# One pass over the adjacency matrix reaches two row blocks further ahead, and pass two gets more buffers: a graph layer with layer norm on one core

### What is the reference?

```
deg = sum(adj, axis=1); d = deg ** -0.5, 0 where infinite
out = (d[:, None] * adj * d[None, :]) @ (x @ weight) + bias
result = layernorm(x + out)          # over the 128 features, eps 1e-5
```

### What was edited?

What it does, part by part:

- `LOOK`: a tile below the diagonal may be multiplied up to two steps before the step of its own row. Step i now loads and multiplies row i + 2's tiles and the tiles of column i - 1 of rows i and i + 1.
- `REACH` is 3 instead of 4 for rows 0 to 4: five more tiles are read twice.
- Second readings fill steps 14 and 15 up, and row 1 follows row 0 in pass two.
- Splitting begins at step 8 instead of 9.
- A split product makes its eight matmuls with tile_hi first, then the four with tile_lo. ACT may overwrite a tile_hi after the eight (`hi_multiplied`) and after DVE's subtraction.
- In pass two there are five tile_hi buffers instead of three (two tile buffers become tile_hi), rounding stands two products ahead, four rows have room for x_in and z instead of two, and the timetable of a row's end is wider (12 rounds instead of 9).

Counted from the lists that both versions build (products and tile loads in each step; 16 is pass two):

| step | 0-7 | 8 | 9 | 10 | 11 | 12 | 13 | 14 | 15 | 16 | all |
|---|---|---|---|---|---|---|---|---|---|---|---|
| products before | 53 | 13 | 14 | 14 | 15 | 16 | 17 | 18 | 19 | 77 | 256 |
| of them split | 0 | 0 | 12 | 12 | 13 | 14 | 15 | 16 | 17 | 77 | 176 |
| loads before | 128 | 16 | 17 | 16 | 16 | 16 | 16 | 16 | 16 | 72 | 329 |
| products now | 64 | 14 | 15 | 16 | 17 | 18 | 19 | 13 | 12 | 68 | 256 |
| of them split | 0 | 12 | 13 | 14 | 15 | 16 | 17 | 13 | 12 | 68 | 180 |
| loads now | 142 | 19 | 18 | 18 | 18 | 18 | 18 | 11 | 9 | 63 | 334 |

The diff, cut to its core:

```diff
     HI = 3
     HEAD, MID = 1, 6
-    SPLIT_FROM = 9
+    SPLIT_FROM = 8
     PLAIN = 2
-    AHEAD = 1
-    REACH = [4, 4, 4, 4, 4, 3, 3, 3, 3, 3, 3, 3, 3, 2, 1, 0]
+    AHEAD, AHEAD_SECOND = 1, 2
+    ROWS = 4
+    MORE_HI = 2
+    LOOK = [0,1,2,2,2,2,2,2,2,2,2,2,2,2,1,0]
+    REACH = [3,3,3,3,3,3,3,3,3,3,3,3,3,2,1,0]
...
     def row_of(turn):
-        return turn if turn < NT else 0 if turn == NT else TURNS - turn
+        return turn if turn < NT else turn - NT if turn < NT + 2 else TURNS + 1 - turn
...
+    def lower_step(row, col):
+
+        return min(i for i in range(col + 1, row + 1) if row <= i + LOOK[i])
+
+    second_left = list(second)
+
     def step(i):
 
-        lower = [("product", i, j) for j in range(i)] if i < NT else [("product", t, j) for t, j in second]
+        lower = [("product", row, j) for row in range(i, NT) for j in range(row) if lower_step(row, j) == i]
         ready = [item for item in lower if item[2] != i - 1]
+        while second_left and (i == NT or NT - 2 <= i and len(ready) < HEAD + MID):
+            now_ready = [p for p in second_left if p[1] < i - 1 or len(ready) >= HEAD + MID]
+            second_left.remove(now_ready[0])
+            ready.append(("product", *now_ready[0]))
+        lower = ready + [item for item in lower if item[2] == i - 1]
...
+    first_second = min(product_no[t, j] for what, t, j in plan[NT] if what == "product")
+    fetched = []
 
     def with_fetches(items):
 
@@ -111,12 +127,10 @@
         for what, t, j in items:
             if what == "product":
                 n = product_no[t, j]
-                if n < first_ahead:
-                    got.append(("fetch", t, j))
-                else:
-                    if n == first_ahead:
-                        got += [("fetch", *p) for p in products[n:n + AHEAD]]
-                    got += [("fetch", *p) for p in products[n + AHEAD:n + AHEAD + 1]]
+                ahead = 0 if n < first_ahead else AHEAD if n < first_second else AHEAD_SECOND
+                for p in products[len(fetched):n + ahead + 1]:
+                    fetched.append(p)
+                    got.append(("fetch", *p))
...
+    HI_SLOTS = list(range(HI)) + list(range(HI + OWN - MORE_HI, HI + OWN))
+
+    hi_of, hi_before, in_turn = [], [], list(range(HI))
+    for n, p in enumerate(split):
+        if product_no[p] == first_second:
+            in_turn = list(range(HI, HI + MORE_HI)) + in_turn
+        b = in_turn.pop(0)
+        in_turn.append(b)
+        hi_before.append(max((m for m in range(n) if hi_of[m] == b), default=None))
+        hi_of.append(b)
...
-    WHOLE, TURN_BACK, RESIDUAL, SQUARES, VARIANCE, SHIFT, STORE = 1, 2, 3, 5, 7, 8, 9
+    WHOLE, TURN_BACK, RESIDUAL, SQUARES, VARIANCE, SHIFT, STORE = 1, 3, 4, 6, 8, 10, 12
...
-        z = sums[:, 0:2 * TILE].rearrange("p (b i c) -> p b i c", b=2, c=C)
-        x_in = sums[:, 2 * TILE:4 * TILE].rearrange("p (b i c) -> p b i c", b=2, c=C)
+        rows_in_sums = sums[:, :].rearrange("p (b i c) -> p b i c", b=4, c=C)
+        z = [rows_in_sums[:, 0], rows_in_sums[:, 1], scaled[:, 2, 0], scaled[:, 3, 0]]
+        x_in = [rows_in_sums[:, 2], rows_in_sums[:, 3], scaled[:, 2, 1], scaled[:, 3, 1]]
...
-                if e >= 2:
-                    dve.wait_ge(y_stored[b], 16 * (e // 2))
-                    dve.wait_ge(variance_ready, e - 1)
+                if e >= ROWS:
+                    dve.wait_ge(y_stored[b], 16 * (e // ROWS))
+                    dve.wait_ge(variance_ready, e - ROWS + 1)
...
-                if n >= HI:
-                    wait_product(act, *split[n - HI])
-                elif n in lent_to:
-                    act.wait_ge(multiplied, lent_to[n])
-                nc.scalar.activation(tile_hi[n % HI][:, :], tile(t, j), ACT.Copy).then_inc(hi_ready, 1)
+                if hi_before[n] is not None:
+                    act.wait_ge(hi_multiplied, hi_before[n] + 1)
+                    act.wait_ge(lo_ready, hi_before[n] + 1)
+                elif HI_SLOTS[hi_of[n]] in lent_to:
+                    act.wait_ge(multiplied, lent_to[HI_SLOTS[hi_of[n]]])
+                nc.scalar.activation(tile_hi[hi_of[n]][:, :], tile(t, j), ACT.Copy).then_inc(hi_ready, 1)
...
+                        for row in range(2, ROWS):
+                            wait_product(act, NT - 1, row)
+                            load_rows(row)
...
-                    columns = slice(k * TILE, (k + 1) * TILE)
-                    nc.tensor.matmul(bank, lo, tile_hi[n % HI][:, columns], start=(first and k == 0), stop=False,
-                                     skip_group_check=again)
-                    nc.tensor.matmul(bank, hi, tile_hi[n % HI][:, columns], start=False, stop=False,
-                                     skip_group_check=again)
-                    if k == 0:
-                        pe.wait_ge(lo_ready, n + 1)
-                    mm = nc.tensor.matmul(bank, hi, tile_lo[slot][:, columns], start=False,
-                                          stop=(last and k == KB - 1), skip_group_check=again)
+                    moving = tile_hi[hi_of[n]][:, k * TILE:(k + 1) * TILE]
+                    nc.tensor.matmul(bank, lo, moving, start=(first and k == 0), stop=False, skip_group_check=again)
+                    mm = nc.tensor.matmul(bank, hi, moving, start=False, stop=False, skip_group_check=again)
+                mm.then_inc(hi_multiplied, 1)
+                pe.wait_ge(lo_ready, n + 1)
+                for k in range(KB):
+                    mm = nc.tensor.matmul(bank, factors[:, j, 1, k, :], tile_lo[slot][:, k * TILE:(k + 1) * TILE],
+                                          start=False, stop=(last and k == KB - 1), skip_group_check=again)
                 mm.then_inc(multiplied, 1)
```

More of the change, by code:

```diff
@@ L149, in normalized_adjacency_layernorm @@
     SLOTS = HI + OWN + LENT
+    HI_SLOTS = list(range(HI)) + list(range(HI + OWN - MORE_HI, HI + OWN))
[7 more added lines that the diff above has]
+        hi_of.append(b)
     def lent_until(slot):
-        if slot < HI:
-            return place["fetch", split[slot][0], split[slot][1]]
+        if slot in HI_SLOTS:
+            t, j = split[hi_of.index(HI_SLOTS.index(slot))]
+            return place["fetch", t, j]
         if slot >= HI + OWN:
@@ L170, in normalized_adjacency_layernorm @@
         fits = [s for s in range(SLOTS) if lent_until(s) > until
-                and (after[0] == "product" or HI <= s < HI + OWN)]
+                and (after[0] == "product" or s not in HI_SLOTS and s < HI + OWN)]
         slot = min(fits, key=lambda s: (free_at[s], lent_until(s)))
@@ L224, in normalized_adjacency_layernorm @@
         tile_hi = [sb(f"tile_hi{b}", [P, CELLS], f32r) for b in range(HI)]
-        for s in range(OWN):
+        for s in range(OWN - MORE_HI):
             sb(f"own{s}", [P, CELLS])
+        tile_hi += [sb(f"tile_hi{b}", [P, CELLS], f32r) for b in range(HI, HI + MORE_HI)]
         with nc.sbuf_tensor("scaled", [P, NT, 2, KB, C], f32) as scaled:
@@ L243, in normalized_adjacency_layernorm @@
         bias_sum = sb("bias_sum", [P, 1])
[L244 to L248, removed]
+        z_sum = sb("z_sum", [P, ROWS, KB])
+        square_sum = sb("square_sum", [P, ROWS, KB])
+        variance = sb("variance", [P, ROWS, KB])
+        rstd = sb("rstd", [P, ROWS, KB])
+        shift = sb("shift", [P, ROWS, KB])
         minus_mean = total
-        z = sums[:, 0:2 * TILE].rearrange("p (b i c) -> p b i c", b=2, c=C)
-        x_in = sums[:, 2 * TILE:4 * TILE].rearrange("p (b i c) -> p b i c", b=2, c=C)
+        rows_in_sums = sums[:, :].rearrange("p (b i c) -> p b i c", b=4, c=C)
+        z = [rows_in_sums[:, 0], rows_in_sums[:, 1], scaled[:, 2, 0], scaled[:, 3, 0]]
+        x_in = [rows_in_sums[:, 2], rows_in_sums[:, 3], scaled[:, 2, 1], scaled[:, 3, 1]]
         ident = folded[:, 0:C]
@@ L268, in normalized_adjacency_layernorm @@
         xt_loaded = sem("xt_loaded")
-        x_loaded = [sem(f"x_loaded{b}") for b in range(2)]
-        y_stored = [sem(f"y_stored{b}") for b in range(2)]
+        x_loaded = [sem(f"x_loaded{b}") for b in range(ROWS)]
+        y_stored = [sem(f"y_stored{b}") for b in range(ROWS)]
         park_stored = [sem(f"park_stored{b}") for b in range(2)]
@@ L428, in rest_of_tile @@
                 wait_loaded(dve, (t, j))
-                nc.vector.tensor_tensor(tile_lo[slot_of[t, j]][:, :], tile(t, j), tile_hi[n % HI][:, :].bitcast(f32),
+                nc.vector.tensor_tensor(tile_lo[slot_of[t, j]][:, :], tile(t, j), tile_hi[hi_of[n]][:, :].bitcast(f32),
                                         ALU.subtract).then_inc(lo_ready, 1)
@@ L470, in mean_shift @@
             def mean_shift(e):
-                b = e % 2
+                b = e % ROWS
                 dve.wait_ge(rstd_ready, e + 1)
@@ L616, in squares_of @@
                 for k in range(KB):
-                    nc.scalar.activation(x_in[:, b, k, :], z[:, b, k, :], ACT.Square,
+                    nc.scalar.activation(x_in[b][:, k, :], z[b][:, k, :], ACT.Square,
```

(12 more changed lines are left out.)

23 lines of the change are left out of this document (12 added, 11 removed).

### Where does the old version spend its time?

One profiled execution on the slowest core, in us unless ns is written; L12 is line 12 of the kernel. 1 busy time (PEld: TensorE's weight loads), 2 busy tenths in 40 slices (PEclk: granted clock), 3 DMA queues, 4 the chain that ended last, 5 costly groups with the idle time before them and its releaser, 6 DMA issues. The chain is left out here.

```text
span 1022.7 us, 8679 instructions
## 1 busy us (share of the span) xinstructions
PE 838.8 (82%) x3072; PEld 555.1 (54%) x3072; DVE 766.1 (75%) x618; ACT 433.7 (42%) x511; POOL 76.8 (8%) x38
## 2 busy tenths in 40 slices
PE   0125394887999999898989999999999888888886
PEld 0112142343444445566666767787887666666664
DVE  5895976748364366979796979786888778888875
ACT  0000000000000113645555566665768777777774
POOL 0000000000000001010101010101010221222110
PEclk9977696989999999999999999999999999999998
DMA  8999999999999989989988988898999989999920
GB/s 365 421 422 421 421 421 421 393 371 404 383 419 422 422 326 377 365 340 366 361 318 320 379 316 340 335 383 345 377 369 387 364 328 353 345 348 352 347 94 21
DMA packets 58218, 364.63 MB, mean 357 GB/s; under 512 B 6464, under 2 KB 6848, under 8 KB 16064
## 3 DMA queue, kind: packets, MB, share of 16 engines
q1 hardware_dynamic: 49824, 349.26, 86.7%
q10 hardware_dynamic: 8352, 14.81, 3.9%
HBM read 356.71 MB, written 7.34 MB: 356 GB/s over the span
## 5 line engine op out<-in xcount | busy, mean ns | idle before, releaser
L429 DVE TENSOR_TENSOR tile_lo<-tile,tile_hi 128x2048 fp32r<-128x2048 f32 x169 | 383.9, 2288 | 79.7 <-ACT tile_hi L563 79.4
L563 ACT ACTIVATE tile_hi<-tile 128x2048 fp32r<-128x2048 f32 x169 | 319.1, 1912 | 119.0 <-PE acc L726 80.6
L726 PE MATMUL acc<-tile_lo,factors 128*128 128x512 f32 x676 | 272.3, 403 | 46.5 <-DVE tile_lo L429 46.3
L720 PE MATMUL acc<-tile_hi,factors 128*128 128x512 f32 x704 | 280.8, 399 | 1.7 <-DVE factors L421 1.7
L722 PE MATMUL acc<-tile_hi,factors 128*128 128x512 f32 x704 | 274.8, 390 | 0.0
L708 PE MATMUL acc<-tile,scaled 128*128 128x512 f32 x456 | 207.2, 607 | 43.1 <-DMA tile<-adj_t 43.1
L378 DVE TENSOR_TENSOR sums<-sums,tile 128x2048 f32<-128x2048 f32 x86 | 197.0, 2291 | 12.3 <-DMA tile<-adj_t 10.7
L726 PEld LDWEIGHTS acc<-tile_lo,factors 128*128 128x128 f32 x676 | 126.7, 187 | 102.5 <-DVE tile_lo L429 77.8
L708 PEld LDWEIGHTS acc<-tile,scaled 128*128 128x128 f32 x456 | 87.1, 195 | 148.1 <-issue 102.4
L720 PEld LDWEIGHTS acc<-tile_hi,factors 128*128 128x128 f32 x704 | 132.3, 188 | 30.7 <-DVE factors L421 5.2
L722 PEld LDWEIGHTS acc<-tile_hi,factors 128*128 128x128 f32 x704 | 132.3, 188 | 29.2 <-issue 1.7
(11 more groups left out here) (50 smaller groups left out, 352.8 us busy)
## 6 DMA issues: line engine op xcount, KB each, us to landing
tile<-adj_t SPq DMA_DIRECT2D x299, 1024.0 KB, 7.1
tile_by_factors<-adj_t SPq DMA_DIRECT2D x21, 1024.0 KB, 14.9
tile_by_hi<-adj_t SPq DMA_DIRECT2D x9, 1024.0 KB, 13.1
xt_in<-x_t SPq DMA_DIRECT2D x16, 256.0 KB, 11.5
sums<-x ACTq DMA_DIRECT2D x16, 256.0 KB, 6.3
out<-sums ACTq DMA_DIRECT2D x16, 256.0 KB, 6.5
xt_in<-parked ACTq DMA_DIRECT2D x12, 256.0 KB, 6.3
parked<-whole_t ACTq DMA_DIRECT2D x6, 256.0 KB, 7.5
```

The lines of the kernel that those rows point to most:

```text
L429: nc.vector.tensor_tensor(tile_lo[slot_of[t, j]][:, :], tile(t, j), tile_hi[n % HI][:, :].bitcast(f32), ALU.subtract).then_inc(lo_ready, 1)
L563: nc.scalar.activation(tile_hi[n % HI][:, :], tile(t, j), ACT.Copy).then_inc(hi_ready, 1)
L720: nc.tensor.matmul(bank, lo, tile_hi[n % HI][:, columns], start=(first and k == 0), stop=False, skip_group_check=again)
L726: mm = nc.tensor.matmul(bank, hi, tile_lo[slot][:, columns], start=False, stop=(last and k == KB - 1), skip_group_check=again)
```

### How fast was the old version?

| | |
|---|---|
| median of 3 runs | 1024.67 us (1023.43 to 1028.29) |
| the profiled execution | 1024.46 us, span of its instructions 1022.7 us |
| busy: PE, DVE, ACT, POOL | 838.8, 766.1, 433.7, 76.8 us |
| transfers | 364.63 MB, mean 357 GB/s |

### Did it help?

Run time went down by 4.2%.

The changed kernel takes 981.59 us in the median (980.8 to 983.47), the kernel before 1024.05 us on the same chip: a ratio of 0.9583 with a 95% interval of 0.956 to 0.9605. The forecast was 994 us, in a range of 978 to 1021. The profiled execution has a span of 981.7 us, against 1022.7.

What follows compares the result with a forecast made beforehand. Transfers bound steps 0 to 7, PE and DVE in turn steps 8 to 15, a ring of PE, DVE and ACT waits pass two. 775 + 204.9 + 12.5 = 992.2 us span, plus 1.8: 994 us, range 978 to 1021.

Steps and rivals of the forecast that it cites:

- Transfers set steps 0 to 7: Steps 0 to 7: transfers still set the pace, 14 more loads add 34.9 us, the stage ends at 376.8 us.
- the recovered pauses: Steps 0 to 7: of 10.6 us lost to transfer pauses, 0 to 8 us come back, taken as 3.
- Rivals 2 and 4: 2: more transfer pauses in steps 2 to 8, 1014 us, chance 0.12; 4: queue runs dry every step, slower, 0.05.
- Steps 8 to 13: Two products more per step add 4.4 or 5.4 us each: 330.0 us, 324 after the late remainder's saving.
- 52 to 57 us: Sign expected in the next profile: the time that each of steps 8 to 13 takes.
- Remainder last: Steps 8 to 13: PE asking later for tile_lo removes waits, 1 us per step, 6 us in all.
- Steps 14 and 15: 25 split products take 68.0 us, small matmuls and the chain 3 us per step: 74 us.
- Pass two: 68 products: more buffers and lead cut the row cycle from 14.06 to 12.1 us, 204.9 us together.
- Rival 1: Pass two: POOL's power still costs DVE 0.9 us in each row, 13.5 us, 1007 us in all; chance 0.14.
- Rival 3: Pass two keeps its 14.06 us cycle, the ring closed elsewhere, as by ACT's order: +29.4, 1023 us; chance 0.07.
- Rival 5: Whole kernel: memory gives only its mean of 357 GB/s, so five more tiles make it 1038 us; chance 0.04.
- The end: From the last product to the end: more store and squares work falls behind it, 12.5 us instead of 10.3.

Runs made afterwards that it cites:

- e1: Changed kernel with a split product's matmuls in the old order, the wait for tile_lo before the third: 985.73 us, ratio 0.9627.
- e2: Changed kernel with three tile_hi buffers and one product of lead in pass two: 984.36 us, ratio 0.9606.
- e8: Changed kernel with old matmul order, three tile_hi buffers and one product of lead, keeping the new timetable and four rows: 989.4 us, ratio 0.9652.
- e3: Changed kernel with the old timetable of a row's end (1, 2, 3, 5, 7, 8, 9): 1009.6 us, ratio 0.9856.
- e4: Changed kernel with the old order of products (LOOK all 0, REACH with its fours, splitting from step 9): 987.15 us, ratio 0.9639.
- e5: Changed kernel with a row end's transposes two rounds behind its last product instead of three: 982.61 us, ratio 0.9587.
- e6: Changed kernel with the shift one round behind the variance, as before: 983.0 us, ratio 0.9588.

### Why was the prediction right in size, and where a step failed?

- *Transfers set steps 0 to 7: right.* 417 GB/s, and 14 loads more. The term mis-sized is the recovered pauses: I took 3 of 10.6 us; the stage ended 5.1 us earlier, which makes 8.1. At 417 GB/s it loses 370.7 x 4 / 421 = 3.5 us, which makes about 7. Rivals 2 and 4 did not happen; SP's waits behind PE's plain products shrank from 262.0 us to this:

```profile
SPq L369 <- PE acc L740: 184.1, 50, 14.0
```

- *Steps 8 to 13: right in sum (321.0 for 324), wrong inside.* Steps 8 to 10 took 150.8 us for a forecast of 162.7 less 3. Of the 8.9 us, 4.4 are a miscount: I took 12 large DVE operations for the body of step 9 before, but it had 7 products and 6 additions, 13, so steps 8 and 9 gain one operation each and not two. The rest shows as less idle time of DVE, which fell from 6.7 to 3.3 us in step 9 and from 6.7 to 5.3 in step 10; why was not tested. Steps 11 to 13 took 170.2 us for 167.3 less 3. Before, they took 152.1, and six products more are 16.3 us of PE. PE's idle time there is 6.8 us and was 6.2, so the late remainder saved nothing: PE's waits for it fell from 5.5 to 0.3 us, and waits for DVE's sums and factors came in their place. The granted clock is 0.97 in steps 11 and 12, where it was 1.00; by an estimate from these windows that is at most 0.03 x 111.6 = 3.3 us. The sign "52 to 57 us" missed in four of the six steps.
- *Remainder last: 1 us per step.* e1 puts it at 4.1 us for all; I had 6. The sum is near, but the six equal parts are not shown; steps 11 to 13 had nothing of it.
- *Steps 14 and 15: 4.7 us too low.* Beyond the 68.0 us of the products they took 10.7 us where I had 6. PE is idle for 5.0 us of it, 3.1 of them behind DVE's factors (L449) at two places and 1.4 behind `folded`. ACT waits 11.6 us for loads, but PE does not wait for tile_hi there.
- *Pass two: the size was right (a steady cycle of 12.0 us for 12.1, 198.2 us for 204.9 in all), the cause was wrong.* The step that failed is this: "With five tile_hi buffers and two products of lead, a row's end on DVE [...] no longer reaches PE". Buffers and lead are worth 2.8 us (e2), with the remainder 7.8 (e8). I had put the timetable inside the 12.1 as a saving of 0.90 and 0.85 us of DVE and given it no term of its own; it is 28 us (e3). That the cycle came out is luck in this sense: the part that carried it was in the bundle, but it was not the part that I had reasoned with. My figure for DVE's largest piece was short, too: from 866.95 us, where the row's end begins, to the next subtraction at 869.84 it is 2.9 us with a wait of 0.85, not 1.4. The rows for the right cause were there: in the row's end of before, DVE's shift waits 0.90 us and later stands for ACT, while ACT's store waits for the shift, 14 times in the stretch of the earlier trace rows, which now happens once:

```profile
ACT sums L630 <- DVE shift L474: 20.7, 14, 1.7
DVE shift L474 <- POOL rstd L520: 12.0, 14, 0.9
```

  I summed the waits as a ring of buffers and did not ask which instruction ACT stood at while DVE lacked tile_hi.
- *Rivals.* Rival 1 is refuted; see the last section. Rival 3, an unchanged cycle, did not come true, with 12.0 us. But its mechanism, ACT's own order, was nearer to the cause than mine: with all the new buffers and the old timetable the cycle is 14.1 us (e3), just as it says. It got 0.07 because "the waits are between exactly the three that get buffers", and that argument was wrong. Rival 5 is refuted by a mean of 377 GB/s. By the 358 GB/s that it cites, its time would be 369.9 / 0.358 + 1.8 = 1035 us and not 1038.
- *The range.* 8 us of pauses and a cycle of 11.5 give 978 us of span, so 980 of time.
- *What running ahead is worth.* My own sum held it: a start 23 us later against nine products of 2.9 us. e4 shows 5.6 us. The first and largest part of the change gives the least per line.
- *The end: 12.1 us for 12.5.* ACT is busy for 8.19 of it instead of 3.29, and the last store waits half a microsecond for the one before.

### What carries over to other kernels?

Where engines walk through one list in order, ask of each dependency between two engines how many items of work lie between giver and taker. Here the one from the shift to the store mattered: at a distance of none or one round, DVE and ACT both stopped in every cycle, whatever the buffers were, and no engine looked full. Others at a distance of one cost nothing that can be told (e5, e6), so try each one by itself. Before buying buffers, follow the longest wait to the instruction that the other engine is standing at. Moving work into an early stage that transfers bound costs a transfer's time for each load: here 2.49 us against the 2.9 us saved later per product, so large moves gave little.
